# Who spreads the turned picks: four casts out of PSUM moved from VectorE to ScalarE in an expert retrieval

## The diff under test

Four operations for each tile of 128 rows, two casts of the two indices (64 partitions x 512 outputs) and two of the first part of the weight (64 x 256), leave VectorE's `take_picks` and become activations with the function Copy on ScalarE, in a new function `spread_picks`. It waits for the transposes, and for the one-hots that read the same buffers before; VectorE waits for ScalarE in their place. In ScalarE's order they stand behind the GELUs for the second tile of a turn, and behind the first exponential for the first tile. The number of VectorE's own chained steps falls from 30 to 28 a turn.

```diff
--- before.py
+++ after.py
@@ -557,12 +557,12 @@
         xh_ready, xl_ready = sig("b_xh", 1), sig("b_xl", 1, 1)
         sims_done, topk_read = sig("b_sims", 2, 2), sig("b_topk_read", 2, 1)
         topk_done, map_done, exp_done = sig("b_topk", 2), sig("b_map", 2, 1), sig("b_exp", 2)
-        cat_ready, tr_done = sig("b_cat", 2), sig("b_tr", 2)
+        cat_ready, tr_done, spread_done = sig("b_cat", 2), sig("b_tr", 2), sig("b_spread", 2)
         gen_ready, w_done, h_done = sig("b_gen", 4), sig("b_w", 16, 8), sig("b_h", 16, 4)
         down_done, gelu_done = sig("b_down", 16), sig("b_gelu", 16, 2)
         up_done, x2_done = sig("b_up", 2), sig("b_x2", 2, 1)
         rows_in, kept = sig("b_rows_in", 16), sig("b_kept", 32, 32)
-        DVE_FIRST, DVE_TURN = 17, 30
+        DVE_FIRST, DVE_TURN = 16, 28
         POOL_TILE = 7
         dve_own, pool_own = sig("b_dve_own"), sig("b_pool_own")
         block = own.enter_context(nc.Block())
@@ -796,28 +796,46 @@
                 act.wait_ge(topk_done.sem, topk_done.at(j, t + 1))
                 act.activation(expo[:, :, :], delta[:, :, :], ACT.Exp).then_inc(exp_done.sem, 1)
 
-            def gelus(j):
-                for g in range(NV // 2):
+            def gelus(j, groups=range(NV // 2)):
+                for g in groups:
                     act.wait_ge(down_done.sem, down_done.at(j, g + 1))
                     act.activation(gated[:, 2 * g:2 * g + 2, :].rearrange("p v n -> p (v n)"), down_b[g % 2][:, :], ACT.Gelu) \
                         .then_inc(gelu_done.sem, 1)
+
+            def spread_picks(j, t):
+
+                act.wait_ge(gen_ready.sem, gen_ready.at(j, 2 * t))
+                act.wait_ge(tr_done.sem, tr_done.at(j, t + 1))
+                for r in range(2):
+                    on = slice(64 * r, 64 * r + 64)
+                    view = tr_b[on, 0:3 * P].rearrange("p (a n) -> p a n", a=3)[:, :, 64 * r:64 * r + 64]
+                    act.activation(uv[on, :, :, :], view[:, 0:2, :].unsqueeze(3).to_broadcast([64, 2, PICKS, 4]), ACT.Copy)
+                    last = act.activation(part[on, 0, :, :], view[:, 2, :].unsqueeze(2).to_broadcast([64, PICKS, 4]), ACT.Copy)
+                last.then_inc(spread_done.sem, 1)
 
             normalise(0)
             split_high(0)
             exps(0, 0)
             normalise(1)
-            gelus(0)
+            gelus(0, range(0, NV // 4))
+            spread_picks(0, 0)
+            gelus(0, range(NV // 4, NV // 2))
             exps(0, 1)
+            spread_picks(0, 1)
             split_high(1)
             exps(1, 0)
+            spread_picks(1, 0)
             exps(1, 1)
             with act.Fori(0, BLOCKS - 2) as i:
                 normalise(i + 2)
                 gelus(i + 1)
+                spread_picks(i + 1, 1)
                 split_high(i + 2)
                 exps(i + 2, 0)
+                spread_picks(i + 2, 0)
                 exps(i + 2, 1)
             gelus(BLOCKS - 1)
+            spread_picks(BLOCKS - 1, 1)
 
         @block.vector
         def _(dve):
@@ -885,17 +903,7 @@
                 last.then_inc(cat_ready.sem, 1)
 
             def take_picks(j, t, chain):
-                four = [64, PICKS, 4]
-
-                dve.wait_ge(tr_done.sem, tr_done.at(j, t + 1))
-                for r in range(2):
-                    on = slice(64 * r, 64 * r + 64)
-                    view = tr_b[on, 0:2 * P].rearrange("p (a n) -> p a n", a=2)
-                    dve.tensor_copy(uv[on, :, :, :], view[:, :, 64 * r:64 * r + 64].unsqueeze(3).to_broadcast([64, 2, PICKS, 4]))
-                    last = dve.tensor_copy(part[on, 0, :, :],
-                                           tr_b[on, 2 * P + 64 * r:2 * P + 64 * r + 64].unsqueeze(2).to_broadcast(four))
-                chain.link(last)
-                chain.wait()
+                dve.wait_ge(spread_done.sem, spread_done.at(j, t + 1))
                 for r in range(2):
                     on = slice(64 * r, 64 * r + 64)
                     last = dve.tensor_tensor(rest[on, :], tr_b[on, 2 * P + 64 * r:2 * P + 64 * r + 64], part[on, 0, :, 0],
```

## The program it belongs to

```python
sim = einsum('pbnhd,hkpd->pbnhk', q, keys)             # q = batchnorm(x) @ w_q.T
s, i = top_k(sim, 8)                          # for each of two key halves
all_scores = sx[..., :, None] + sy[..., None, :]
scores, pk = top_k(all_scores, 8)             # 8 of the 64 pairs
idx = ix * 64 + iy  at pk
o = einsum('bnd,bnhkd->bnhk', inputs, key_in[idx])
o = gelu(o) * softmax(scores)
out = einsum('bnhk,bnhkd->bnd', o, key_out[idx])
```

## Where the time went without the edit

| | before |
|---|---|
| median of 3 runs | 2377.64 us (2376.55 to 2379.75) |
| the profiled execution | 2378.84 us, span 2377.1 us |
| mean granted TensorE clock | 0.951 |
| busy: PE | 2057.1 us (87%) |
| busy: DVE (VectorE) | 1833.2 us (77%) |
| busy: ACT (ScalarE) | 758.2 us (32%) |
| busy: POOL (GpSimd) | 405.0 us (17%) |

### Profiler output for the unedited kernel

The page is one execution under the profiler, slowest core; times in us unless marked ns, Lnnn a source line. Parts: engine busy times, 40 slices in busy tenths (PEclk is TensorE's granted clock), DMA queues, the critical chain, the costliest instruction groups (busy, mean ns, idle before and its releaser), DMA issues. The chain is left out here.

```text
span 2377.1 us, 46371 instructions
## 1 busy us (share of the span) xinstructions
PE 2057.1 (87%) x16902; PEld 1708.1 (72%) x16902; DVE 1833.2 (77%) x5404; ACT 758.2 (32%) x1437; POOL 405.0 (17%) x438
## 2 busy tenths in 40 slices
PE   5658689888988898889888998688898998989887
PEld 3547488787878797879787887466666766666675
DVE  5755988898889888988898886586866868686684
ACT  4434021112111211122012210454545545454552
POOL 3322321212121212121212120200000000000000
PEclk9878799999999999999999999799999999999998
DMA  5540000000000000000000000200000000000000
GB/s 159 172 169 10 1 15 14 9 11 7 13 13 7 7 13 13 7 7 13 13 7 7 13 9 7 75 1 27 0 26 0 26 0 26 26 0 26 0 18 9
DMA packets 51154, 58.10 MB, mean 24 GB/s; under 512 B 4000, under 2 KB 46240, under 8 KB 51104
## 3 DMA queue, kind: packets, MB, share of 16 engines
q1 hardware_dynamic: 48928, 53.23, 7.1%
q10 hardware_dynamic: 2176, 4.19, 0.5%
HBM read 40.64 MB, written 16.78 MB: 24 GB/s over the span
## 5 line engine op out<-in xcount | busy, mean ns | idle before, releaser
L731 PE MATMUL b_bank<-key_up,key_rows 128*128 128x256 f32 x2048 | 449.0, 380 | 8.2 <-DVE key_rows L942 8.2
L731 PEld LDWEIGHTS b_bank<-key_up,key_rows 128*128 128x128 f32 x2048 | 387.7, 190 | 70.4 <-DVE key_rows L942 12.0
L722 PE MATMUL b_bank<-b_weigh_v,b_hot_u 128*128 128x64 bf16 x6144 | 223.0, 205 | 100.3 <-DVE key_rows L942 100.3
L722 PEld LDWEIGHTS b_bank<-b_weigh_v,b_hot_u 128*128 128x128 bf16 x6144 | 220.4, 106 | 104.3 <-issue 101.8
L55 PE MATMUL b_bank<-b_x_hi,b_key_lo 128*128 128x256 f32 x1024 | 292.5, 286 | 0.3 <-ACT key_rows L802 0.3
L56 PE MATMUL b_bank<-b_x_lo,b_key_hi 128*128 128x256 f32 x1024 | 285.9, 279 | 0.0
L57 PE MATMUL b_bank<-b_x_hi,b_key_hi 128*128 128x256 f32 x1024 | 285.6, 279 | 0.0
L802 ACT ACTIVATE key_rows<-b_bank 128x512 f32<-128x512 f32 x256 | 153.0, 598 | 290.1 <-PE b_bank L57 290.1
L930 DVE TENSOR_TENSOR b_weigh_v<-b_hot_v,b_part 64x1024 bf16<-64x1024 bf16 x384 | 243.5, 687 | 0.9
L1451 ACT ACTIVATE c_probs<-c_score,c_nmax 128x576 f32<-128x576 f32 x256 | 188.8, 739 | 166.4 <-DVE c_nmax L1563 162.1
L797 ACT ACTIVATE b_expo<-b_delta 128x64 f32<-128x64 f32 x32 | 8.2, 256 | 715.0 <-DVE b_coords L864 715.0
(11 more groups left out here) (224 smaller groups left out, 3777.8 us busy)
## 6 DMA issues: line engine op xcount, KB each, us to landing
a_xa<-in_x_dram SPq DMA_DIRECT2D x8, 512.0 KB, 3.7
a_xr<-in_x_dram SPq DMA_DIRECT2D x8, 512.0 KB, 4.6
key_rows<-in_L_ffn_key_in_dram SPq DMA_DIRECT2D x8, 512.0 KB, 4.8
key_up<-in_L_ffn_key_out_dram SPq DMA_DIRECT2D x8, 512.0 KB, 5.8
x_rows<-a_x SPq DMA_DIRECT2D x8, 512.0 KB, 3.5
x_norm_t<-a_xt ACTq DMA_DIRECT2D x8, 512.0 KB, 2.8
b_x_raw<-x_norm_t SPq DMA_DIRECT2D x16, 256.0 KB, 2.7
b_x_rows<-x_rows SPq DMA_DIRECT2D x16, 256.0 KB, 2.7
```

Of the source, the lines that this page charges most:

```text
L722: last = pe.matmul(w_b[q % 4][:, mm * 64:(mm + 1) * 64], hot_u[h][:, m, :], weigh_v[h][:, k, m, :, :].rearrange("p r v -> p (r v)"), start ...
L731: last = pe.matmul(up_b[:, 0:D], gated[:, v, t * P:(t + 1) * P], key_up[:, v, :], start=(v == 0), stop=(v == NV - 1))
```

## On the chip

Change in run time: -2.3%.

| | before | after |
|---|---|---|
| median | 2377.1 us (2375.68 to 2379.75, 4 runs) | 2323.23 us (2322.8 to 2324.64, 4 runs) |
| ratio, 95% interval | | 0.9773 (0.9756 to 0.979) |
| span of the profiled execution | 2377.1 us | 2321.1 us |
| mean granted TensorE clock | 0.951 | 0.962 |

The account below looks back on a forecast made before the run. VectorE was taken to set the time up to the gate, with about 5.6 us in hand on TensorE's side. 15 x 4.1 = 62 us gave 2316 us; 2 us for the subtraction gave 2314 us, between 2301 and 2329.

Parts of the forecast that it names:

- What was removed: VectorE's two spreads in a turn, first cast to subtraction: 2.09 us each, so 4.18 us off a turn.
- That ScalarE would be in time: Second spread behind ScalarE's last GELU: ends at 894.0 to 894.5 us, VectorE comes at 894.38; costs 0 to 0.2 us.
- last turn: Sixteenth turn of the expert retrieval: no next tile to choose, so TensorE bounds it and it gains about nothing.
- what a shifted VectorE meets: First spread's 1.28 us subtraction, shifted 2 us earlier, may shrink while other operations may be held up; 2 us gain booked.
- fifteen turns of full gain: Expert retrieval, all sixteen turns but the last: 4.1 us each, 62 us in sum.
- the 62 us that the forecast had for the casts: Casts taken off VectorE in the expert retrieval: 15 x 4.1 = 62 us, or 2316 us.

Follow-up runs that it names:

- light GpSimd: GpSimd's eight index operations a tile left out, its `x_lo` subtraction kept: of the kernel before, 2343.73 us; of the changed kernel, 2282.23 us.

## Afterwards

### Why the gain was 54 us and not 63

The words used here: a turn handles 256 rows in two tiles of 128. A spread is the set of four casts that copies a tile's picks fourfold out of PSUM. The one-hot comparisons of VectorE use it, TensorE multiplies the one-hots into the weights, and the gate is VectorE's multiplication of the weights into the GELU results. GpSimd's index operations turn the coordinates of the picks into indices.

**The main cause of the gain is shown.** The eight casts of a turn lay on a stretch in which VectorE alone set the time, from the row addition that ends a turn to the first gate, with TensorE waiting 6.49 us at the end of it. Handing both spreads to ScalarE took 2.84 us off this stretch (34.55 to 31.71 us, means of fourteen turns) and 3.70 us off the turn (78.47 to 74.77). Fourteen turns make 51.8 of the 56.0 us between the two profiled executions; between the medians it is 53.9 us. With only the first tile's spread moved the kernel took 2352.69 us, with only the second's 2350.77, against 2376.63 for the kernel before beside them; 23.9 and 25.9 us make up most of the 53.9 together. So neither spread had been work in idle time.

**What was removed: the size was right.** The prediction took 2.09 us for each spread, from first cast to subtraction, 4.18 us a turn. After the change the subtraction follows the row addition at once (837.04 and 837.38 us).

**That ScalarE would be in time: right, with more to spare.** The prediction gave ScalarE's four operations for the second tile 2.0 to 2.4 us, and VectorE 0 to 0.2 us of waiting. They took 1.73 us (863.38 to 865.11 us), and VectorE came 1.39 us after their end. In the last turn, where VectorE has no picks to choose, it waited 5.04 us for ScalarE; the forecast had that turn gain nothing, and it gained 0.4 us. With GpSimd's index operations left out of the changed kernel VectorE came earlier and waited for ScalarE in every turn, mostly 0.49 us: so ScalarE's arrival is the next limit.

**The step that failed: what a shifted VectorE meets.** The prediction saw a subtraction of 1.28 us in the first tile's spread, expected some of it to vanish and other operations perhaps to be held up instead, and booked the net effect as a gain of 2 us for the whole kernel. The subtraction did come down to 0.23 us, but GpSimd's operations start from another event, the choice of the picks, that did not move with the casts. VectorE's next operations slid under them: casts of 0.29 us took 0.84, 0.59 and 1.15 us, and the wide comparison 3.38 us in place of 2.29. In the stretch this cost 4.18 - 2.84 = 1.34 us a turn, 19 us in fourteen. The rows of one turn add up to it: over the undisturbed durations (0.29 us for a cast, 0.23 for the subtraction, 2.29 for the comparison) the changed kernel lost 0.55 + 0.30 + 1.09 + 0.86 = 2.80 us on three casts and the comparison, and the kernel before 0.12 + 1.05 + 0.02 + 0.30 = 1.49 us on three casts and the subtraction, 1.31 us less. That GpSimd is the cause of the long durations is shown: with its index operations left out of the changed kernel the comparison averaged 2.284 us in place of 2.753 and the casts 0.294 us in place of 0.571 and 0.836. The Trainium skill, "SBUF — State Buffer", section "Who interferes with whom", describes this: VectorE and GpSimd share a pair of ports as an exclusive lock, which a VectorE operation takes with two inputs in SBUF, against a GpSimd one that reads SBUF, or in some fast modes of a cast, and the later one waits for the whole of the earlier. The rows agree: the comparison of 840.70 us took 1.09 us more beside GpSimd's operation that began at 840.41, and gates, which read one input from PSUM, kept their 0.69 us beside GpSimd.

**Two more terms were missing, and gave 0.87 us a turn back.** First the clock. TensorE's wait ahead of the second half of the weights went from 6.49 to 3.61 us, and in the turn shown these weights then ran at half clock for some 3.4 us in place of 5.1; the first gate, which follows them part by part, took 5.82 us on average in place of 6.74, 0.92 us a turn or 13 us that no sum had. With GpSimd's index operations left out and a wait of 2.39 us the gate averaged 5.00. The wait does not fix the clock by itself: with the first spread alone, waits of 5.0 us were followed in turns by weights of 4.50 and of 5.28 us and gates of 5.98 and 6.75 us. That the gate follows the weights' clock rests on such pairs and on these means; no run changed the clock alone. The Trainium skill, "TensorE: Matmul & The Clock Gate", section "What's actually happening", has the array fall back to 1.2 GHz after idling; the windows of the two turns agree, 0.50 granted behind the wait and 1.00 from 906.4 us on (874.1 after the change). Second, the other half of the turn: two comparisons that GpSimd held up cost 2.04 us in one turn. Of this 1.25 us went into waits for TensorE that had been there (0.97 us ahead of the row addition, 0.28 ahead of the second gate), and by the starts 0.63 us a turn were left on average. As VectorE then came later to the second gate, TensorE's weights were already there and this gate ran without stalls: 0.58 us back.

The sum by turn: -2.84 - 0.92 + 0.63 - 0.58 = -3.71 us. The prediction had -4.1 and counted fifteen turns of full gain; there were fourteen, and start, last turn and the rest of the kernel gave 4.2 us.

**How far the contention explains the shortfall.** With GpSimd's index operations left out of both kernels the change was worth 61.5 us, 4.31 us a turn. That is 7.6 us more than with them, where the forecast was off by 9, but it is less than the 75 to 95 us expected of this pair. In the stretch itself the change was then worth only 2.60 us a turn, no more than the 2.84 us with all of GpSimd's work: the subtraction that GpSimd kept held VectorE up by 0.99 us in the turn shown, and VectorE waited 0.49 us for ScalarE. The gain over the full GpSimd came at the first gate (1.35 against 0.92 us) and in the comparisons behind it. So the test shows what makes single operations long; that the shortfall of the stretch would go with GpSimd's work was not shown and rests on the sum of the rows. The agreement of 61.5 with the 62 us that the forecast had for the casts is a sum of parts of both signs.

### What to carry to other kernels

An operation taken off an engine that sets the time is worth its price only if what follows it on that engine does not slide under another engine's work: look for operations of one line with two durations (0.23 and 1.28 us here), find which neighbour they pair with, and ask what stands there after the shift. A wait of TensorE that gets shorter can pay twice, since the work behind it may run at the higher clock; the granted clock by windows shows it, and it takes several turns to see, as equal waits had different clocks behind them here. Moving a PSUM cast with a broadcast to an idle ScalarE cost no more there than on VectorE, and a margin for its arrival can be read from the timeline.

### What the runs showed of the hardware

- ScalarE writes the fourfold bf16 spread out of PSUM faster than VectorE did: 588 against 685 ns for 64 x 512 outputs, 367 against 414 ns for 64 x 256, means of 64 operations each.
- A comparison of VectorE (128 x 4096, bf16, both inputs in SBUF) has two durations: in the changed kernel 37 of 64 took 2.28 or 2.29 us and 27 took 3.35 to 3.39 us. Each of the 27 began 0.28 to 0.55 us behind an operation of GpSimd. Where the comparison began first, at 725.85 us, it kept its 2.28 us, and GpSimd's subtraction for `x_lo`, begun at 726.27, took 3.00 us in place of 1.27.
- How long TensorE works at half clock behind an idle gap is not fixed by the gap. In the kernel before, behind 5.94 to 6.50 us, the gate took 6.73 to 6.76 us in each of fourteen turns. Behind 5.0 us, with the first spread alone, it took 5.98 and 6.75 us in alternate turns. Behind 3.61 us it was about 3.4 us at half clock in one turn and none in another. Behind 2.39 us, in the changed kernel with the light GpSimd, eleven gates of fourteen took 4.79 us, and in the other three turns the weights took 4.22 to 4.35 us at a mean granted clock of 0.63 to 0.66.
- This gives turns of two lengths: with the first spread alone, or in the kernel before with the light GpSimd, they alternate between about 76.3 and 77.3 us, where the kernel before has 78.5 in all but its first. The gate is 5.98 us long in the short ones and 6.75 in the long ones.
